# A linear-attention stage with its constants loaded one stage ahead, its key bias as one 3-row bf16 product, and two batches interleaved

### Which function is being tuned?

```python
qk = x @ Wqk + bqk
q = jax.nn.elu(qk[..., :c]) + 1.0
k = jax.nn.elu(qk[..., c:]) + 1.0
# split into heads; q_r, k_r = _rope(q), _rope(k); v = x
kmean = kh.mean(axis=2)
z = 1.0 / (jnp.einsum('bhnd,bhd->bhn', qh, kmean) + 1e-06)
kv = jnp.einsum('bhnd,bhne->bhde', k_r * scale, vh * scale)
out = jnp.einsum('bhnd,bhde->bhne', q_r, kv) * z[..., None]
lepe = jax.lax.conv_general_dilated(v_ncw, lepe_w, window_strides=(1,), padding=[(1, 1)], feature_group_count=c, ...)
return out + lepe + lepe_b
```

### What does the change do?

- The stage's constants get tiles of their own (`LinearConsts`) that live through the feed-forward stage and linear attention. Their loads are issued at the end of the feed-forward stage's loads, and the zeros are stored from that stage too, once its biases are merged.
- The key bias comes as three equal rows of 512 columns. GpSimd splits it into three bf16 rows (high part, rest, rest of the rest), and one product of a 3-row bf16 tile of ones with them starts each 512-column bank of keys.
- TensorE's order puts the four projections of batch b+1 between the steps of batch b. VectorE and ScalarE follow the same order.
- The sum over keys moves from VectorE (`tensor_reduce`) to three adds on GpSimd; the last add of the output to the residual moves to GpSimd too. `mixed` gets two buffers. The normalizers' product moves to another bank and behind the numerators.

The diff, cut to its core:

```diff
@@ task_ffn
+                for dst, src in lc.loads:
+                    sp.dma_start(dst[:], d[src]).then_inc(lc.loaded, 16)
+                sp.wait_ge(bias_kept, 3)
+                zeros_out(sp, k)
             def _(pool):
+                pool.memset(k.xa[:], 0.0).then_inc(k.zeroed, 1)
@@ linear_attention, GpSimd
-                pool.memset(k.xa[:], 0.0).then_inc(k.zeroed, 1)
+                chain.do(pool.memset(ones3[:], 1.0))
+                chain.do(pool.tensor_copy(bias16[:, 0], lc.b_k3[:]))
+                chain.do(pool.tensor_tensor(bias_left[:], lc.b_k3[:], bias16[:, 0], ALU.subtract))
+                chain.do(pool.tensor_copy(bias16[:, 1], bias_left[:]))
+                chain.do(pool.tensor_tensor(bias16[:, 2], bias_left[:], bias16[:, 1], ALU.subtract))
+                for i in range(3):
+                    chain.do(pool.tensor_scalar(bias16[:, i], bias16[:, i], lc.unit3[:, i:i + 1], None, ALU.mult))
+                chain.do(pool.tensor_tensor(bias3[:], bias16[:, 0], bias16[:, 1], ALU.add))
+                chain.do(pool.tensor_tensor(bias3[:], bias3[:], bias16[:, 2], ALU.add))
...
+                def key_sum(b):
+                    if b >= 2:
+                        pool.wait_ge(ksum_done, b - 1)
+                    v = kk[:, b % 2]
+                    chain.do(pool.tensor_tensor(k_part[:], v[:, 0:4], v[:, 4:8], ALU.add))
+                    chain.do(pool.tensor_tensor(k_part[:, 0:2], k_part[:, 0:2], k_part[:, 2:4], ALU.add))
+                    pool.tensor_tensor(k_sum[:, b % 2], k_part[:, 0], k_part[:, 1], ALU.add).then_inc(ksum_ready, 1)
...
+                def add_mixed(g):
+                    pool.wait_ge(lepe_used, g + 1)
+                    hv = hres[:, GT * g:GT * g + GT, :].rearrange("p n c -> p (n c)")
+                    pool.tensor_tensor(hv, hv, mixed[:, g % 2, :], ALU.add).then_inc(h3_ready, 1)
+                for b in range(-1, B):
+                    if b + 1 < B:
+                        key_sin(2 * b + 2)
+                        key_sin(2 * b + 3)
+                        key_sum(b + 1)
+                        query_sin(2 * b + 2)
+                    if b >= 0:
+                        add_mixed(2 * b)
+                    if b + 1 < B:
+                        query_sin(2 * b + 3)
+                    if b >= 0:
+                        add_mixed(2 * b + 1)
+                    if b + 1 < B:
+                        shifted(2 * b + 2)
+                        shifted(2 * b + 3)
@@ linear_attention, VectorE
+                for b in range(B):
+                    keep_m2(b)
+                    if b + 1 < B:
+                        elu(2 * b + 2, 0)
+                    keep_kv(b)
+                    if b + 1 < B:
+                        elu(2 * b + 3, 0)
+                    keep_kv_rot(b)
+                    if b + 1 < B:
+                        elu(2 * b + 2, 1)
+                    output(2 * b)
+                    if b + 1 < B:
+                        elu(2 * b + 3, 1)
+                    output(2 * b + 1)
@@ linear_attention, TensorE
-                            for j in range(GT):
-                                at = 1 + (GT * h + j) * P
-                                out = bank[:, j * P:(j + 1) * P]
-                                pe.matmul(out, ones[0:1, :], b_k[:], start=True, stop=False)
-                                last = pe.matmul(out, x_t[:, b, at:at + P], w_qk[:, H:2 * H], start=False, stop=True)
+                        pe.matmul(bank[:], ones3[:], bias3[:], start=True, stop=False)
+                        for j in range(GT):
+                            at = 1 + (GT * h + j) * P
+                            last = pe.matmul(bank[:, j * P:(j + 1) * P], x_t[:, b, at:at + P], lc.w_qk[:, H:2 * H],
+                                             start=False, stop=(j == GT - 1))
...
-                    if b < B:
-                        project(b)
-                    if b >= 1:
-                        matrices(b - 1)
-                        outputs(2 * b - 2)
-                    for g in range(2 * b + 2, min(2 * b + 4, NG)):
-                        norm.pe(pe, g)
-                    if b >= 1:
-                        outputs(2 * b - 1)
+                    matrices(b)
+                    if b + 1 < B:
+                        project(2 * b + 2, 0)
+                    turn_back(b)
+                    if b + 1 < B:
+                        project(2 * b + 3, 0)
+                    turn_again(b)
+                    if b + 1 < B:
+                        project(2 * b + 2, 1)
+                    outputs(2 * b)
+                    if b + 1 < B:
+                        project(2 * b + 3, 1)
+                    if b + 2 < B:
+                        for g in (2 * b + 4, 2 * b + 5):
+                            norm.pe(pe, g)
+                    outputs(2 * b + 1)
```

More of the change, by code:

```diff
@@ L753, in _, with __init__, linear_attention @@
                         product(u - 1)
-def linear_attention(nc, d, k):
+class LinearConsts:
+    def __init__(self, stage):
+        sb = stage.sb
+        self.w_qk = sb("w_qk", [P, 2 * H], F32)
+        self.b_q = sb("b_q", [P, 1], F32)
+        self.b_k3 = sb("b_k3", [3, GC], F32)
+        self.unit3 = sb("unit3", [3, 3], F32)
+        self.ones = sb("ones", [P, 1], F32)
+        self.cos_tok, self.sin_tok = sb("cos_tok", [P, TB, H], F32), sb("sin_tok", [P, TB, H], F32)
+        self.cos_feat, self.sin_feat = sb("cos_feat", [P, S], F32), sb("sin_feat", [P, S], F32)
+        self.rot, self.rot_t = sb("rot", [P, P], F32), sb("rot_t", [P, P], F32)
+        self.head_mask = sb("head_mask", [P, P], F32)
+        self.head_cols = sb("head_cols", [P, NH], F32)
+        self.lepe_w = sb("lepe_w", [P, 3], F32)
+        self.lepe_b = sb("lepe_b", [P, H], F32)
+        self.loaded = stage.sem("loaded")
+        self.loads = ((self.w_qk, "w_qk"), (self.b_q, "b_q"), (self.b_k3, "b_k3"), (self.unit3, "unit3"), (self.ones, "ones"),
+                      (self.cos_tok, "cos_tok"), (self.sin_tok, "sin_tok"), (self.cos_feat, "cos_feat"),
+                      (self.sin_feat, "sin_feat"), (self.rot, "rot"), (self.rot_t, "rot_t"),
+                      (self.head_mask, "head_mask"), (self.head_cols, "head_cols"), (self.lepe_w, "lepe_w"),
+                      (self.lepe_b, "lepe_b"))
+        self.n_loaded = 16 * len(self.loads)
+def linear_attention(nc, d, k, lc):
     hres = k.hres
@@ L804, in linear_attention, with unit, tok, feat @@
         norm = Norm(st, "n0", tile_of(hres), tile_of(xn), [k.ps[0], k.ps[1]], copy_out, k.ident)
[L805 to L813, removed]
+        def unit(g, query):
+            return 4 * (g // 2) + 2 * query + g % 2
+        def tok(t, g):
+            return t[:, g // 2 % 2, GT * (g % 2):GT * (g % 2) + GT, :].rearrange("p n c -> p (n c)")
+        def feat(t, g):
+            return t[:, g // 2 % 2, g % 2 * GC:(g % 2 + 1) * GC]
+        def half(t, g):
+            return t[:, GT * (g % 2):GT * (g % 2) + GT, :].rearrange("p n c -> p (n c)")
+        def cols(t, g):
+            return t[:, g % 2 * GC:(g % 2 + 1) * GC]
         with nc.Block() as block:
@@ L817, in _ @@
             def _(sp):
-                for dst, src in loads:
-                    sp.dma_start(dst, d[src]).then_inc(loaded, 16)
-                zeros_out(sp, k)
+                sp.wait_ge(lc.loaded, lc.n_loaded)
             @block.gpsimd
             def _(pool):
-                pool.memset(k.xa[:], 0.0).then_inc(k.zeroed, 1)
+                chain = Chain(pool, pool_chain)
+                pool.wait_ge(lc.loaded, lc.n_loaded)
                 for b in range(B):
@@ L827, in _ @@
                     pool.memset(x_t[:, b, S + 1:S + 2], 0.0).then_inc(pads_ready, 1)
[L828 to L849, removed]
@@ new lines, in _, with shifted @@
+                chain.do(pool.tensor_tensor(bias3[:], bias16[:, 0], bias16[:, 1], ALU.add))
+                chain.do(pool.tensor_tensor(bias3[:], bias3[:], bias16[:, 2], ALU.add))
+                pool.sem_inc(bias_ready, 1)
+                lepe_b4 = lc.lepe_b[:, None, :].to_broadcast([P, GT, H])
+                def shifted(g):
+                    pool.wait_ge(norm.xn_ready, g + 1)
+                    hv = hres[:, GT * g:GT * g + GT, :]
+                    chain.do(pool.tensor_tensor(hv, hv, lepe_b4, ALU.add))
@@ L854, in _ @@
                 norm.dve(dve, chain, 0, ahead=True)
-                norm.dve(dve, chain, 2, ahead=True)
-                dve.wait_ge(loaded, 16 * len(loads))
+                dve.wait_ge(lc.loaded, lc.n_loaded)
                 for j in range(3):
-                    dve.tensor_scalar(lepe_diag[:, j, :], k.ident[:], lepe_w[:, j:j + 1], None,
+                    dve.tensor_scalar(lepe_diag[:, j, :], k.ident[:], lc.lepe_w[:, j:j + 1], None,
                                       ALU.mult).then_inc(lepe_ready, 1)
[L861 to L877, removed]
-                        else:
[L879 to L885, removed]
@@ L887, in matrices, with elu @@
```

(161 more changed lines are left out.)

111 lines of the change are left out of this document (44 added, 67 removed).

### What did one profiled run look like?

How to read it: one execution, slowest core, us unless ns; L and a number is a source line. 1 busy time by engine, 2 the same in 40 slices (tenths; PEclk the granted TensorE clock), 3 DMA queues, 4 the chain that set the end, 5 groups by cost and what they waited for, 6 DMA issues and landing times. The chain is left out here.

```text
span 1285.6 us, 17029 instructions
## 1 busy us (share of the span) xinstructions
PE 953.5 (74%) x5335; PEld 562.8 (44%) x5335; DVE 778.9 (61%) x2234; ACT 569.8 (44%) x1005; POOL 432.7 (34%) x627
## 2 busy tenths in 40 slices
PE   2487405997488971625999999999999940999990
PEld 1263403865367771411233333333333220999990
DVE  3255874248664428815988889889888420454534
ACT  0335106023432100920466666766667730765653
POOL 6741330050252205322000145125224344455554
PEclk9999999599568886865799999999999975999995
DMA  2210003000830000194003031230300071898906
GB/s 55 53 34 1 0 3 150 1 1 1 323 153 1 1 1 14 68 170 106 2 2 50 2 59 40 32 51 16 54 2 8 11 295 27 264 328 293 295 24 200
DMA packets 64559, 102.65 MB, mean 80 GB/s; under 512 B 12415, under 2 KB 46192, under 8 KB 63434
## 3 DMA queue, kind: packets, MB, share of 16 engines
q1 hardware_dynamic: 55690, 90.83, 24.8%
q0 software_dynamic: 6656, 8.44, 2.4%
q10 hardware_dynamic: 2112, 2.10, 0.5%
HBM read 75.80 MB, written 30.80 MB: 83 GB/s over the span
## 5 line engine op out<-in xcount | busy, mean ns | idle before, releaser
L1365 DVE TENSOR_REDUCE att_maxes<-psum 128x1 f32<-128x512 f32 x512 | 326.1, 684 | 46.9 <-PE psum L1596 40.1
L1557 ACT ACTIVATE rt_arena<-psum 128x1024 f32<-128x1024 f32 x256 | 252.8, 1022 | 150.5 <-PE psum L1615 147.9
L1596 PE MATMUL psum<-rt_arena 96*128 96x512 bf16 x512 | 189.5, 406 | 20.7 <-DVE att_vv L1359 10.3
L1615 PE MATMUL psum<-rt_arena 99*128 99x512 bf16 x512 | 154.3, 384 | 1.0 <-DMA rt_arena<-max_dram 0.6
L1628 PE MATMUL psum<-rt_arena,att_vv 128*32 128x512 f32 x1024 | 137.0, 608 | 0.6 <-ACT rt_arena L1557 0.6
L1596 PEld LDWEIGHTS psum<-rt_arena 96*128 96x128 bf16 x512 | 49.9, 98 | 196.2 <-DVE att_maxes L1365 143.2
L1893 ACT ACTIVATE moe_he<-psum,rt_b 128x256 f32<-128x256 f32 x256 | 102.0, 475 | 52.0 <-PE psum L1918 51.7
L1825 POOL DMA_INDIRECT y_dram<-moe_ye,moe_dest x80 | 77.8, 973 | 86.4 <-DVE moe_ye L1873 56.8
L1918 PE MATMUL psum<-moe_xe_t,rt_arena 128*128 128x128 f32 (+1 forms) x512 | 81.5, 303 | 1.6 <-DVE moe_xe_t L1865 1.6
L1924 PE MATMUL psum<-rt_arena,moe_he 128*128 128x128 f32 x632 | 80.9, 275 | 1.0 <-ACT moe_he L1893 1.0
L1278 POOL TENSOR_SCALAR att_neg_max<-att_row_max 128x16 f32<-128x16 f32 x16 | 4.1, 257 | 223.5 <-DVE att_row_max L1372 223.5
(11 more groups left out here) (291 smaller groups left out, 1703.4 us busy)
## 6 DMA issues: line engine op xcount, KB each, us to landing
rt_arena<-in_moe_w SPq DMA_DIRECT2D x64, 576.0 KB, 5.7
rt_arena<-terms_dram SPq DMA_DIRECT2D x96, 128.0 KB, 6.3
moe_xe<-buf_dram SPq DMA_DIRECT2D x64, 130.0 KB, 5.4
buf_dram<-xa SPq DMA_DIRECT2D x4, 2048.0 KB, 15.7
terms_dram<-att_terms SPq DMA_DIRECT2D x16, 384.0 KB, 5.6
ffn_tv_w<-in_tv_w SPq DMA_DIRECT2D x2, 2048.0 KB
y_dram<-xa SPq DMA_DIRECT2D x2, 2048.0 KB, 26.0
moe_y_got<-y_dram SPq DMA_DIRECT2D x4, 512.0 KB, 8.4
```

The source lines that it names most:

```text
L1365: dve.reduce_max(maxes[:, w % 2, i % MAXES:i % MAXES + 1], spare_bank(n)[:], AXX).then_inc(bank_freed, 1)
L1557: act.activation(probs[:, t % P_SLOTS, :], pair, ACT.Exp, scale=DH ** -0.5).then_inc(exp_done, 1)
L1596: pe.matmul(take_bank(n)[:], q6[0:ROWS, slot, h, qt * P:(qt + 1) * P], k6[0:ROWS, slot, h, half * GC:(half + 1) * GC], start=True, stop=Tr ...
L1615: last = pe.matmul(k.ps[t % 2 * 2 + j][:], k6[0:ROWS + 3, slot, h, kt * P:(kt + 1) * P], q6[0:ROWS + 3, slot, h, qh * GC:(qh + 1) * GC], s ...
```

### How long did it take before?

| | |
|---|---|
| median of 3 runs | 1286.02 us (1285.54 to 1289.68) |
| profiled execution | 1287.43 us, span 1285.6 us |
| mean granted TensorE clock | 0.877 |
| PE busy over the span | 953.5 us (74%) |
| DVE busy | 778.9 us (61%) |
| ACT busy | 569.8 us (44%) |
| POOL busy | 432.7 us (34%) |
| stage of linear attention | about 326 to 490 us |
| a bf16 product 96x128 by 96x512 in the next stage | 406 ns mean |
| a POOL tensor_tensor of 128x512 in this stage | 1263 to 1773 ns |
| a DVE tensor_tensor of 128x512 in this stage | 692 ns |

### Faster or slower?

New time over old: 0.9714, so faster.

The changed kernel takes 1252.64 us (median of 4 runs, 1250.04 to 1253.72) beside 1287.84 us of the kernel before: a ratio of 0.9714, 95% interval 0.9696 to 0.9732, so about 35 us less. The profiled execution took 1250.04 us (span 1248.2 us).

The account below looks back on a forecast made before the run. TensorE was taken to set the pace of linear attention. The terms -18 (bias), -12 (clock), -7 (gaps), -3 (start) and +2 (added costs) summed to -38 us, giving 1248 us, range 1230 to 1266.

Parts of the forecast that it names:

- The bias itself: Key bias in linear attention: 21.4 us of one-row f32 records become an estimated 3 us; about 18 us saved, all on path.
- The clock: Linear attention: without one-row products the other 108 us of TensorE work runs at a mean clock nearer 0.88; 12 us saved.
- That one-row products go with a lower clock: Second projection's bias and key pairs: records go from 0.49 to 0.80 us; one-row products thought to help pull the clock down.
- Gaps: TensorE's 20.7 us idle in linear attention: next batch's projections fill waits, key sum leaves VectorE; 7 us filled.
- The start: First product of linear attention no longer waits for constants: about 3 us of its 3.31 us gap go.
- Added costs: Last residual add on GpSimd costs 1 us at the end; earlier zero stores and constant loads contending with feed-forward, 1 us.
- The rival: GpSimd's sums and adds and units before matrix copies lengthen each batch's chain about 10 us; clock low; 1295 us; slower 0.04.

### Why was the prediction right in its time and partly wrong in its reasons?

The forecast was 1248 us, from 38 us less; the kernel took 1252.64 us, 35 us less. The two profiled executions differ by 37.4 us, and 29.7 us of that stand before the next stage starts (its first VectorE instruction moved from 491.3 to 461.6 us). All shares below are of TensorE between the first projection and the last product of linear attention, where its work fell from 129.3 to 102.2 us and its idle time from 18.0 to 15.4.

**The main cause.** Two things, and each was shown without the other (the kernels with the new bias or the new order alone had the early constants too).

First, before the change one-row f32 bias products took turns with the 128-row key products, and in that pattern TensorE starts a product every 0.42 us instead of every 0.22 us at the same upper clock. Merely making the old bias products 128 rows deep (padded with zero rows), with the same count, columns and order, took the kernel to 1273.05 us, beside 1289.08 us of the kernel before, and TensorE's work in the stage from 129.3 to 102.3 us, about what the whole change reached. Gathering them into 8 wide one-row products, a quarter of the alternations, gave 1275.5 us beside 1288.9 us.

Second, in the old order VectorE copied a 128x128 matrix only after the next batch's four units; with the new bias (8 products of three bf16 rows) and the old order TensorE waited 18.9 us for that copy in place of 7.3, and the kernel took 1276.17 us. The new order with the old bias took 1270.84 us. The new order also holds the key sum and the last add on GpSimd, and no run shows what each of these gives.

Between first projection and last product, the bias is worth 12.1 us in the old order and 13.6 us in the new one; the order is worth 16.1 us with the old bias and 17.6 us with the new one. The order also brings the first projection nearer to the stage's start, by 3.5 to 4.3 us (15.6 to 12.1 with the new bias, 14.0 to 9.7 with the old one).

Step by step:

- **The bias itself, 18 us.** Right as a term: its rows went from 21.4 to 3.9 us, 17.5 us. "All on the path" was wrong in part: with the old order much of it came back as waiting for VectorE (idle 18.0 to 31.0 us).
- **The clock, 12 us on the other products, put down to one-row products.** This step failed in where its 12 us came from. The rest of TensorE's work did shrink, by 9.6 us (107.9 to 98.3). But 8.9 of those are the key products (21.8 to 12.9 us), which were slow at the upper clock too: four of them took 1.95 us between one-row neighbours and 1.16 us behind one wide product, which by these rows is an estimated 6 us for the eight units. Clearly the clock's are the query products, 14.1 to 10.8 us, and the 2 to 3 us that are left of the key products. The products of the outputs and the convolution took 70.6 us before and 70.2 after. The mean granted clock went from 0.78 to 0.83, not 0.88. The forecast had read the step from 0.49 to 0.80 us a product near 399 us (in the third projection, not the second) as the whole story and had not asked why a key product of 128 columns took 0.42 us from start to start at full clock, while a product of the same shape in the matrices step took half of that.
- **That one-row products go with a lower clock** was right all the same. With only their depth changed to 128 rows the clock rose from 0.78 to 0.86 in the old order, although TensorE idled more, and from 0.80 to 0.95 in the new one, where the kernel took 1249.32 us in place of 1270.84. The clock's part in all of the 27.2 us of work that went is estimated at 12 us: a unit of four key products and its bias took 3.4 us before and 1.47 us after at the upper clock, 15.4 us for the eight units, and the rest is the clock, most of it in the bias and key products themselves.
- **Gaps, 7 us.** The net idle time fell by 2.6 us only, yet the new order was worth far more, 15.6 us of idle time against the new bias in the old order (31.0 to 15.4). The size was off because the gaps were counted at the old speed of TensorE; a faster TensorE opens larger ones.
- **The start, 3 us from constants loaded early.** Missed: the first projection came 0.5 us sooner, counted from the kernel's start. The gap of 3.31 us that was read there was a wait for VectorE, which itself waited only 1.06 us for the loads and then made the convolution's diagonal matrices; that took 2.81 us beside a GpSimd add, and 0.81 us in the changed kernel. The new order takes them off the path, but GpSimd works from 327.7 to 339.1 us to split a bias of three rows. The first projection stands 12.1 us after the stage's start with the splitting and 9.6 to 9.7 us in the same order without it. Of these 2.4 us, 0.39 are TensorE's own wait for the split bias, and 1.9 are VectorE's first normalizing steps, which took 7.1 us in place of 5.2.
- **Added costs, 2 us.** Near: the stage starts 1.3 us later (no row stood behind the 1 us put down to contention), and its last product is followed by 0.6 us more (4.0 to 4.6 us until the next stage; a GpSimd add stands there in place of a VectorE add).
- **The rival, 1295 us** by longer chains, did not come: GpSimd had 23 us more to do, and TensorE's idle time did not grow.

So the stage gave 29.7 us where the sum had 38, and that the time came so near is in part luck. From the start of the next stage to the end, code that the change did not touch took 794.3 us before and 786.6 us after. In the six experiments it took 790.2, 792.2, 792.4, 795.0, 795.2 and 795.9 us, with no relation to what they changed. So some 5 us of the 35 are in a part whose scatter no run here explained; the profiled execution of the changed kernel was also the fastest of its four, 2.6 us under the median.

The Trainium skill, TensorEngine Tiling (Array Packing), section Key Properties, says that changing the tiling mode drains TensorE. The trace agrees with a drain at each change of depth (0.42 against 0.22 us between starts); that a one-row product is run in another tiling mode is not shown by any run. The Trainium skill, TensorE: Matmul & The Clock Gate, section "Step-by-step: what each phase is for", says that weight loads are pulled ahead of running products when the row groups don't conflict or the load goes to the background weight buffer. The rows agree that a load can run ahead, by 0.11 us with equal depths; with alternating ones it does not run ahead at all, and no run shows why.

### What carries over to other kernels?

Look for TensorE products of small depth between products of full depth: their neighbours pay too. Pad the small operand with zero rows, or gather the small products so that the depth changes seldom; count the changes, not the multiplications. Here padding with zero rows in the new order (1249.32 us) did as well as the three-row bf16 product (1252.64 us; their intervals overlap), and it needs no splitting. When one engine's work shrinks, read again who feeds it: a 0.29 us copy behind other work in a strict order cost TensorE 7.3 us of waits, and 18.9 us once TensorE was faster. And a constant that is derived on a slow engine is ready only when the derivation ends, not when its load lands.

### What did the runs show of the hardware that was not expected?

- A 128-column f32 product of depth 128 starts 0.22 us after the one before it at the upper clock, but 0.42 us when depths 1 and 128 alternate; at the lower clock the steps are 0.43 and 0.72 us.
- For GpSimd three rows of 512 cost about as much as 128: a 3x512 subtraction takes 1.14 us, an addition of 128x512 in the same stage 1.27 us (at 364.78 us). The changed kernel's timeline of POOL, splitting three rows of 512:

```profile
330.53 1.14 POOL L862 TENSOR_TENSOR lin_bias<-lin_bias_left,lin_bias 3x512 bf16<-3x512 f32 x1
331.77 4.90 POOL L864 TENSOR_SCALAR lin_bias<-lin_bias,lin_unit 3x512 bf16<-3x512 bf16 x3
```

- While GpSimd does that, small VectorE instructions beside it stretch. The timeline of DVE in the same 10 us:

```profile
330.59 1.10 DVE L135 TENSOR_TENSOR lin_n_shift<-lin_n_rstd 128x8 f32<-128x8 f32 x1
```

  This product of 8 elements a row takes 0.15 us at that place in the kernel before and in the new order without the splitting. The first normalizing steps took 7.1 us with the splitting, 5.2 us without it, and 6.1 us in the kernel before, where GpSimd zeroes a buffer for 3.5 us at their start. Not every VectorE instruction beside a busy GpSimd stretched.
- The clock also falls without any one-row product: in the changed kernel the product behind a wait of 2.42 us, at 356.86 us, takes 0.80 us, where it takes 0.39 us at the upper clock (412.71 us). A wait of that length does not always go with it: with full-depth bias products in the same order the product behind a wait of 2.66 us took 0.49 us, and from the first projection to the last product of the stage the mean clock was 0.95.
